# Load order, squares on ScalarE, four output buffers and pre-cast expert weights in an eight-core attention and expert kernel

**Profiler page.** The page is one execution under the profiler, slowest core; times in us unless marked ns, Lnnn a source line. Parts: engine busy times, 40 slices in busy tenths (PEclk is TensorE's granted clock), DMA queues, the critical chain, the costliest instruction groups (busy, mean ns, idle before and its releaser), DMA issues.

```text
span 2364.3 us, 45824 instructions; the slowest of 8 cores (2347.3 to 2364.3 us)
## 1 busy us (share of the span) xinstructions
PE 2049.5 (87%) x15712; PEld 998.3 (42%) x15712; DVE 1179.7 (50%) x2131; ACT 769.8 (33%) x1394; POOL 577.9 (24%) x748
## 2 busy tenths in 40 slices
PE   2489999999899884799999999999999976878776
PEld 1244444444444442344444444444444436742222
DVE  1367777787887773233333333333333233545555
ACT  1365445455454430211111111111020104645554
POOL 4133234234233232000000000000000112446554
PEclk9799999999999987899999999999999978978988
DMA  9812211212211239911010101010101089234443
GB/s 110 108 19 42 41 41 42 45 37 47 46 37 37 50 60 152 161 35 37 20 37 12 44 11 45 11 45 11 45 11 36 13 214 157 43 66 101 101 101 101
DMA packets 98255, 140.16 MB, mean 59 GB/s; under 512 B 10384, under 2 KB 49936, under 8 KB 98032
## 3 DMA queue, kind: packets, MB, share of 16 engines
q0 software_dynamic: 50640, 68.46, 20.1%
q1 hardware_dynamic: 47392, 68.77, 10.3%
HBM read 155.71 MB, written 42.47 MB: 84 GB/s over the span
## 4 chain that ended last, share of the span: by engine, by line
PE 64%; DVE 12%; issue 9%; DMA 9%; ACT 2%; POOL 2%; DVEq 1%; SPq 1%; ACTq 0%; POOLq 0%
PE PK L460 13%; PE PK L490 13%; PE PK L466 13%; PE PK L233 9%; DMA y<-OU 4%; PE PK L531 3%; PE PK L241 3%; DMA XP<-x 3%; DVE AM L715 3%; DVE BF L671 2%; DVE TS L727 2%; PE PK L517 2%; DVE SS L730 2%; PE PK L251 1%; DMA X2L<-x2d 1%
## 5 line engine op out<-in xcount | busy, mean ns | idle before, releaser
L1095 ACT ACTIVATE SL<-PK 128x512 bf16<-128x512 f32 (+1 forms) x176 | 105.1, 597 | 755.8 <-PE PK L460 755.8
L852 DVE TENSOR_TENSOR UB<-SL,PK 128x512 bf16<-128x512 bf16 (+1 forms) x176 | 120.9, 687 | 435.0 <-PE PK L466 435.0
L460 PE MATMUL PK<-H,W 128*128 128x512 bf16 (+1 forms) x1408 | 334.6, 381 | 1.6 <-DVE H L811 1.6
L466 PE MATMUL PK<-H,W 128*128 128x512 bf16 (+1 forms) x1408 | 333.2, 379 | 0.0
L490 PE MATMUL PK<-W,UB 128*128 128x512 bf16 x1408 | 306.6, 379 | 0.0
L466 PEld LDWEIGHTS PK<-H,W 128*128 128x128 bf16 (+1 forms) x1408 | 138.3, 98 | 166.5 <-issue 1.3
L490 PEld LDWEIGHTS PK<-W,UB 128*128 128x128 bf16 x1408 | 136.8, 98 | 165.7 <-issue 3.3
L460 PEld LDWEIGHTS PK<-H,W 128*128 128x128 bf16 (+1 forms) x1408 | 134.5, 98 | 158.3 <-issue 9.7
L1226 POOL TENSOR_TENSOR QT<-QR,EQ 128x512 bf16<-128x512 bf16 x64 | 73.6, 1150 | 515.1 <-ACT EQ L1031 515.1
L233 PE MATMUL PK<-HT,WQ 128*128 128x512 bf16 x512 | 138.2, 419 | 35.7 <-ACT UF L989 34.1
L251 PE MATMUL PK<-WO,OT 128*128 128x512 bf16 x512 | 126.8, 393 | 2.1 <-DVE permreg L752 1.3
(11 more groups left out here) (144 smaller groups left out, 3116.9 us busy)
## 6 DMA issues: line engine op xcount, KB each, us to landing
F<-f POOLq DMA_DIRECT2D x8, 2048.0 KB, 20.1
y<-OU SPq DMA_DIRECT2D x32, 512.0 KB, 4.2
W<-w POOLq DMA_DIRECT2D x10, 1024.0 KB, 48.3
XP<-x POOLq DMA_DIRECT2D x34, 256.0 KB, 4.9
x2d<-permreg SPq DMA_DIRECT2D x32, 256.0 KB, 2.1
xsd<-permreg SPq DMA_DIRECT2D x32, 256.0 KB, 2.4
X2L<-x2d SPq DMA_DIRECT2D x32, 256.0 KB, 3.2
XSL<-xsd SPq DMA_DIRECT2D x32, 256.0 KB, 2.8
```

The costliest lines, as they stand in the source:

```text
L460: i = e.matmul(PK[2 * (mc % 2)][0:rows, :], W1[:, kc, mc * 128:mc * 128 + rows], H2[t % 2][:, kc, :], start=(kc == 0), stop=(kc == NKC - 1))
L466: i = e.matmul(PK[2 * (mc % 2) + 1][0:rows, :], W2[:, kc, mc * 128:mc * 128 + rows], H2[t % 2][:, kc, :], start=(kc == 0), stop=(kc == NKC ...
L852: e.tensor_tensor(UB[0:rows, mc, :], SL[k % 2][0:rows, :], PK[2 * (mc % 2) + 1][0:rows, :], ALU.mult).then_inc(S["v_u"], 1)
L1095: e.activation(SL[k % 2][0:rows, :], PK[2 * (mc % 2)][0:rows, :], AF.Silu).then_inc(S["s_silu"], 1)
```

**Starting point.**

| what | value |
|---|---|
| time, median of 3 runs | 2367.89 us (2364.92 to 2378.57) |
| the profiled execution | 2365.85 us |
| its span, slowest core (the cores: 2347.3 to 2364.3) | 2364.3 us |
| TensorE busy | 2049.5 us (87%) |
| VectorE busy | 1179.7 us (50%) |
| ScalarE busy | 769.8 us (33%) |
| GpSimd busy | 577.9 us (24%) |
| GB/s moved by DMA in the first two of 40 equal slices | 110, 108 |
| 200 to 800 us: TensorE, VectorE, ScalarE busy | 547.1, 476.1, 292.7 us of 600 |
| 1100 to 1800 us: TensorE busy, granted clock | 700.0 us of 700, 1.00 |
| 1920 to 1980 us: TensorE busy, granted clock | 35.3 us of 60, 0.74 |
| 2100 to 2364 us: TensorE busy, granted clock | 201.6 us of 264, 0.87 |

**Reference program.**

```python
# attention half: gated linear attention, then a gated FFN
h = rmsnorm(x, g_attn)
q = l2norm(h @ Wq); k = l2norm(h @ Wk); v = h @ Wv     # 16 heads of 64
alpha = sigmoid(h @ Wg)
S = alpha_t * S + k_t v_t^T ; o_t = S q_t              # over 2048 tokens
x2 = x + o @ Wo
h = rmsnorm(x2, g_ffn)
y1 = layernorm(x + x2 + silu(h @ w1) * (h @ w2) @ w3)  # d_ff = 2736
# expert half: groups of 16 tokens, 16 experts x 4 slots
logits = group @ controller + tie
perm = logits == max over the experts (axis e)
sel = perm^T @ group
inner = relu(sel @ f1 + bias)
inter = inner @ f2
y = layernorm(y1 + perm @ inter)
```

**Patch.** Five parts.

1. At the start, constants go on SyncE's queue; on GpSimd's queue x blocks 0 to 3 come first (into eight different buffers for blocks 0 to 7), then weights in the order in which slots use them. The first block of v weights is split in halves. ScalarE squares four blocks of x instead of six before slot 0, and the later blocks one slot later.
2. The squares of q and k move from VectorE to ScalarE, each behind its copy out of PSUM.
3. Four output buffers instead of two; the two new ones lie in rows 0 to 3 of YR, free after output tile 3.
4. f1 and f2 are cast to bfloat16 into DRAM on GpSimd's queue in stage B (windows 0 to 3), and loaded into SBUF from there on SyncE's queue.
5. The relu of the expert layer moves from GpSimd's build of BD to an operation of its own on VectorE after the bias.

```diff
 # vector_A
-        for n in range(4):
-            xnorm(n)
-            hevict(n)
-        xnorm(4)
+        xnorm(0); xnorm(1); hevict(0); xnorm(2)
+        hevict(1); xnorm(3); hevict(2); hevict(3)
...
-            def sqq(h):
-                e.tensor_tensor(SQ[:, :], QR[h % 2][:, :], QR[h % 2][:, :], ALU.mult)
...
                 scan(2 * s + 1)
                 dqk(2 * s)
-                sqq(2 * s + 1)
+            if s + 4 < NS:
+                xnorm(s + 4)
...
-            if s + 5 < NS:
-                xnorm(s + 5)
 # scalar_A
-        e.wait_ge(S["d_const"], 16 * NCONST)
-        for n in range(6):
+        for n in range(4):
             xsq(n)
+        e.wait_ge(S["d_const"], 16 * NCONST)
...
                 qcopy(2 * s)
+                sqq(2 * s)
                 kcopy(2 * s)
                 expE(2 * s)
+                sqk(2 * s)
...
                 lnq(2 * s)
                 expE(2 * s + 1)
                 qcopy(2 * s + 1)
+                sqq(2 * s + 1)
                 lnk(2 * s)
                 kcopy(2 * s + 1)
+                sqk(2 * s + 1)
                 expqk(2 * s)
                 vcopy(0)
+                if s == 0:
+                    xsq(4)
...
-            if s + 6 < NS:
-                xsq(s + 6)
+            if s + 5 < NS:
+                xsq(s + 5)
 # gpsimd_A (constants now on SyncE's queue)
+        for n in range(4):
+            xpload(n)
         wload(WG, "Wg", "d_wg0", 0, 256)
-        wload(WQ, "Wq", "d_wq0", 0, 256)
-        wload(WK, "Wk", "d_wk0", 0, 256)
+        wload(WQ, "Wq", "d_wqk0", 0, 256)
+        wload(WK, "Wk", "d_wqk0", 0, 256)
+        wload(WV, "Wv", "d_wv", 0, 512)
+        xpload(4)
+        xpload(5)
...
+        wload(WV, "Wv", "d_wv1", 512, 1024)
         for b in range(1, 4):
             wload(WG, ...); wload(WQ, ...); wload(WK, ...)
+            if b == 1:
+                xpload(6)
+                xpload(7)
         wload(WO, "Wo", "d_wo", 0, 1024)
 # vector_C
-            e.tensor_tensor(OU[tt % 2][:, half * 512:(half + 1) * 512], PK[6 + half][:, :], ...)
+            e.tensor_tensor(outbuf(tt)[:, half * 512:(half + 1) * 512], PK[6 + half][:, :], ...)
+    def outbuf(tt):
+        return OUX[tt % 2 if tt < 4 else tt % 4]
 # gpsimd_B, windows 0 to 3
+        def f1stage(b):
+            e.dma_start(out=f1d[b], in_=dW["f1"]...[:, :, b * 1024:(b + 1) * 1024])
+        def f2stage(b):
+            e.dma_start(out=f2d[b], in_=dW["f2"][4 * b:4 * b + 4, :, :, :]...)
 # sync_prog
+            if t == NT - 1:
+                e.wait_ge(S["d_fd"], 16 * 8)
+                e.wait_ge(S["p_w2"], NT * FC)
+                f1load(0)
...
+        f1load(1)
+        e.wait_ge(S["p_sel"], 8)
+        f2load(0)
+        e.wait_ge(S["p_sel"], 24)
+        f2load(1)
+        e.wait_ge(S["p_f1"], 32)
+        f1load(2)
...
 # bias, and BD on GpSimd
+            e.tensor_scalar(IN[...], IN[...], 0.0, None, ALU.max)
-                e.tensor_scalar(BD[...], IN[...], 0.0, None, ALU.max)
+                e.tensor_copy(BD[...], IN[...])
```

More of the change, by code:

```diff
@@ L67, in build_nc @@
     y1d = nc.dram_tensor("y1d", [TOK, D], BF16, kind="Internal").ap()
+    f1d = nc.dram_tensor("f1d", [4, 128, NKC, 1024], BF16, kind="Internal").ap()
+    f2d = nc.dram_tensor("f2d", [4, 128, 8, D], BF16, kind="Internal").ap()
     dxt = dx.rearrange("s t d -> (s t) d")
@@ L162, in build_nc @@
     IB = [sbt("IB%d" % i, [128, D], BF16)[:, :] for i in range(12)] + [PREG[:, i * D:(i + 1) * D] for i in range(4)]
-    OU = [sbt("OU%d" % i, [128, D], F32) for i in range(2)]
+    OU = [sbt("OU%d" % i, [128, D], F32)[:, :] for i in range(2)]
     sc.close()
@@ L167, in build_nc @@
     F2v = [F2[i][:, :, :] for i in range(3)] + [F1c0.rearrange("p (j d) -> p j d", d=D)]
+    YRF = YR.bitcast(F32)
+    OUX = OU + [YRF[:, 2 * i:2 * i + 2, :].rearrange("p a d -> p (a d)") for i in range(2)]
     BD = [F1c1[:, i * 1024:(i + 1) * 1024].rearrange("p (j c) -> p j c", c=32) for i in range(2)]
@@ L174, in build_nc @@
     S = {n: top.enter_context(nc.semaphore(n)) for n in (
-        "d_const d_xp0 d_xp1 d_xw0 d_xw1 d_wg0 d_wg1 d_wg2 d_wg3 d_wq0 d_wq1 d_wq2 d_wq3 "
-        "d_wk0 d_wk1 d_wk2 d_wk3 d_wv d_wo d_s20 d_s21 d_ss0 d_ss1 "
+        "d_const d_xp0 d_xp1 d_xw0 d_xw1 d_wg0 d_wg1 d_wg2 d_wg3 d_wqk0 d_wqk1 d_wqk2 d_wqk3 "
+        "d_wv d_wv1 d_wo d_s20 d_s21 d_ss0 d_ss1 "
         "s_ss s_u s_sp s_E s_q s_k s_lq s_lk s_eq s_ek s_v s_o "
-        "v_xn v_ht v_min v_scan v_ref v_dif v_r2 v_d2 v_sq v_sk v_dq v_dk v_A v_kT v_t v_S v_S0 v_x2 "
+        "v_xn v_ht v_min v_scan v_ref v_dif v_r2 v_d2 s_sq s_sk v_dq v_dk v_A v_kT v_t v_S v_S0 v_x2 "
         "g_ra g_r g_q g_k g_xs v_r0 "
@@ L184, in build_nc @@
         "p_y1t v_y1t p_lg v_lg v_gm v_pm p_pt v_pt "
-        "d_yr d_yr7 d_xu0 d_xu1 d_xv0 d_xv1 d_rx d_f10 d_f11 d_f20 d_f21 d_f22 d_f23 d_ou0 d_ou1 "
-        "g_P p_sel v_sel s_sel p_f1 g_ms g_bh g_bd p_f2 v_ib s_ib d_pm d_px0 d_px1 d_px2 v_inn g_px p_sct v_oz v_cst v_cag g_c1 g_c2 g_crs s_out"
+        "d_yr d_yr7 d_xu0 d_xu1 d_xv0 d_xv1 d_rx d_fd d_f10 d_f11 d_f20 d_f21 d_f22 d_f23 d_ou0 d_ou1 d_ou2 d_ou3 "
+        "g_P v_bia p_sel v_sel s_sel p_f1 g_ms g_bh g_bd p_f2 v_ib s_ib d_pm d_px0 d_px1 d_px2 v_inn g_px p_sct v_oz v_cst v_cag g_c1 g_c2 g_crs s_out"
     ).split()}
-    NCONST = len(CN) + 4
+    NCONST = len(CN) + 3
     def xwbuf(n):
@@ L194, in xwsem, with xwcount, xbuf, xsem @@
         return ("d_xv0", "d_xv1", "d_xu0", "d_xu1")[n - NS + 4] if n >= NS - 4 else "d_xw%d" % (n % 2)
+    def xwcount(n):
+        return 32 if n >= NS - 4 else 16 * (n // 2 + 2)
+    def xbuf(n):
+        if n < 8:
+            return (XP[0][:, :], XP[1][:, :], XW[0], XW[1], X2[0], X2[1], XS[0], XS[1])[n]
+        return XP[n % 2][:, :]
+    def xsem(n):
+        return ("d_xp0", "d_xp1", "d_xw0", "d_xw1", "d_xu0", "d_xu1", "d_xv0", "d_xv1")[n] if n < 8 else "d_xp%d" % (n % 2)
+    def xcount(n):
+        return 16 if n < 8 else 16 * (n // 2 - 2)
     def hs(h):
         return slice(h * 64, (h + 1) * 64)
+    def outbuf(tt):
+        return OUX[tt % 2 if tt < 4 else tt % 4]
+    def outfree(tt):
+        if tt < 4:
+            return (S[outsem(tt)], 16) if tt >= 2 else None
+        return {0: (S["d_ou0"], 16 * (tt // 4 + 1)), 1: (S["d_ou1"], 16 * (tt // 4 + 1)),
+                2: (S["d_ou2"], 16 * (tt // 4 - 1)), 3: (S["d_ou3"], 16 * (tt // 4 - 1))}[tt % 4]
+    def outsem(tt):
+        return "d_ou%d" % (tt % 2 if tt < 4 else tt % 4)
     def tensor_A(e):
@@ L230, in fproj @@
                 if s < 4:
-                    e.wait_ge(S["d_%s%d" % (wsem, h // 2)], 16)
+                    e.wait_ge(S["d_%s%d" % (wsem, h // 2)], 16 if wsem == "wg" else 32)
                 for kc in range(NKC):
@@ L238, in vproj @@
                 if s == 0:
-                    e.wait_ge(S["d_wv"], 16)
+                    e.wait_ge(S["d_wv1" if half else "d_wv"], 16)
                 for kc in range(NKC):
@@ L247, in wout @@
                 if w == 0 and half == 0:
-                    e.wait_ge(S["d_wo"], 16)
+                    e.wait_ge(S["d_wo"], 32)
                 e.wait_ge(S["s_o"], 2 * w + 2)
@@ L324, in ssq @@
             def ssq(h):
-                e.wait_ge(S["v_sq"], h + 1)
+                e.wait_ge(S["s_sq"], h + 1)
                 if h > 0:
@@ L330, in ssk @@
             def ssk(h):
-                e.wait_ge(S["v_sk"], h + 1)
+                e.wait_ge(S["s_sk"], h + 1)
                 e.wait_ge(S["s_lq"], h + 1)
@@ L352, in tensor_A @@
                 e.wait_ge(S["s_u"], 2 * s + 1)
-                fproj(P0, WQ, "wq", 2 * j, "p_q")
+                fproj(P0, WQ, "wqk", 2 * j, "p_q")
                 e.wait_ge(S["s_u"], 2 * s + 2)
-                fproj(P1, WK, "wk", 2 * j, "p_k")
+                fproj(P1, WK, "wqk", 2 * j, "p_k")
             if wo:
@@ L369, in tensor_A @@
                 e.wait_ge(S["s_k"], 2 * s + 1)
-                fproj(P1, WQ, "wq", 2 * j + 1, "p_q")
+                fproj(P1, WQ, "wqk", 2 * j + 1, "p_q")
                 ssk(2 * s)
@@ L375, in tensor_A @@
                     e.wait_ge(S["s_q"], 2 * s + 1)
-                fproj(P0, WK, "wk", 2 * j + 1, "p_k")
+                fproj(P0, WK, "wqk", 2 * j + 1, "p_k")
             if gl:
@@ L630, in xnorm @@
                 e.wait_ge(S["p_x"], n - 1)
-            e.tensor_scalar(XN[n % 2][:, :], XP[n % 2][:, :], ST[:, n:n + 1], 32.0,
+            e.tensor_scalar(XN[n % 2][:, :], xbuf(n), ST[:, n:n + 1], 32.0,
                             ALU.mult, ALU.mult).then_inc(S["v_xn"], 1)
@@ L642, in vector_A @@
         e.wait_ge(S["v_r0"], 1)
-        for n in range(4):
-            xnorm(n)
-            hevict(n)
-        xnorm(4)
+        xnorm(0)
+        xnorm(1)
+        hevict(0)
+        xnorm(2)
+        hevict(1)
+        xnorm(3)
+        hevict(2)
+        hevict(3)
         for s in range(NSLOT):
@@ L747, in x2half @@
                 if half == 0:
-                    e.wait_ge(S[xwsem(w)], 16 if w >= NS - 4 else 16 * (w // 2 + 1))
```

(116 more changed lines are left out.)

19 lines of the change are left out of this document (removed).

**Predicted.** TensorE, busy throughout the gated FFN, left nothing to gain there; gains lay in the attention's head and steady part and the expert FFN. 2367.9 - 50 - 30 - 25 - 5 = 2258 us, stated as 2262, range 2215 to 2320 us.

**Outcome.** Change in run time: -5.4%.

The changed kernel took 2242.41 us (median of 4, 2237.95 to 2244.41) against 2366.4 us before: a ratio of 0.946, 95% interval 0.943 to 0.950. It became faster, inside the range that was given.

What follows compares the result with a forecast made beforehand.

Steps and rivals of the forecast that it cites:

- TensorE waits for VectorE's squares, 30 us to be had: Steady attention part: moving squares to ScalarE removes most of 43.5 us q waits, part returns behind an exponential; 30 us gained.
- Head of stage A, 50 us: Start of attention: first gate projection moves from 102.9 us to near 35 us; 50 us gained.
- My bound by the weights: Start of attention: weights, not TensorE, set slots 1 to 3; slot 3 needs about 10 MB, about 95 us at 110 GB/s.
- Stage C, 25 us by the buffers: Expert FFN: four output buffers remove VectorE's 63.6 us of store waits, but statistics and normalisation follow in the chain; 25 us gained.
- The seam between stages B and C, 5 us by bfloat16 weights: Between gated FFN and expert FFN: loading bfloat16 expert weights gives perhaps 5 us, the casts running in DRAM under B.
- The way to slower: Attention: k squares behind the scan's exponential hold TensorE 2.3 us for each of 64, 150 us; kernel ends near 2400 us.

**Why the prediction was right, and where its steps were not.**

**The main cause.** The largest single part of the gain is the move of the q and k squares to ScalarE. With the squares alone put back on VectorE the kernel took 2271.2 us, 54.5 us more than a kernel on the same chip that differs from the changed one only in the relu (2216.7 us). Measured the same way, one part undone at a time and against those 2216.7 us, the new start and x order are worth 45.6 us (2262.35 us without) and the four output buffers 38.0 us (2254.7 us without); the expert weights cast beforehand shorten the selection part by 16 us, and the relu's move gives nothing that shows. They add up to 154 us where 2364.6 - 2216.7 = 148 us were gained; the changed kernel itself shows only 124 us, because some or all cores run at a granted clock of 0.81 for 160 us of stage A. On a second chip the changed kernel had that stretch on four cores alone, and they ended stage A 23 us after a core at full clock in the same execution.

**TensorE waits for VectorE's squares, 30 us to be had: mechanism right, term mis-sized.** I took 43.5 us of the q waits, knocked off a part for k squares stuck behind the small exponential, and got 30. Undoing the move alone cost 54.5 us, and with it undone TensorE waited 31.5 us for the q squares and 23.2 us for the k squares in 660 us of stage A. In the changed kernel its wait for the q squares is gone. The k squares, which stand behind an exponential that waits for VectorE's scan (ScalarE still waits 105.6 us in 52 there), did not hold TensorE: the next q projection lies in between, and it waits 4.5 us in all before the k sums. The two wait rows, 57.6 us in 680 us of stage A, were simply the price, and the discount was wrong.

**Head of stage A, 50 us: the step failed, and the 45.6 us that the new start and x order are worth came near it by luck.** I took the start of the first projection from 102.9 to some 35 us. I read the projection at 102.9 us as that of slot 0, the one at 135.1 us as that of slot 2, and the 44.6 us load as that of x block 4 or 5. The timeline of the kernel before says otherwise, here TensorE's slots 0, 1 and 2:

```profile
43.76 5.52 PE L233 MATMUL PK<-HT,WG 128*128 128x512 bf16 x16 [1.58 <-DVE HT L636]
...
72.10 3.62 PE L233 MATMUL PK<-HT,WG 128*128 128x512 bf16 x16
102.90 3.25 PE L233 MATMUL PK<-HT,WQ 128*128 128x512 bf16 x8 [27.18 <-ACT UF L989]
```

Slot 0 began at 43.8 us; the projection at 102.9 us is slot 1's of q, and slot 3 began at 135 us. What stopped the kernel was slot 1, for 27 us: at the end of slot 0 ScalarE squares x block 6, whose load was queued behind all attention weights. The chain showed the load's 44.6 us from issue, not the idle time, which was 27. The changed kernel begins slot 0 later, at 50.5 us and not at 35, held by a small load of constants (last section). So the start is worth 24 to 25.5 us at the gate projection of slot 4 at equal clock (152.5 and 153.5 us with the old start, 128.0 to 128.5 with the new), 17.5 us in the recorded execution with its low clock. The new places of the x normalisation and the new load order bring 20 us more in the rest of stage A, which I had not seen; with the old ones TensorE waited 19.9 us for ScalarE's logarithm before the k sums, against 4.5 us. My bound by the weights (10 MB at 110 GB/s set slots 1 to 3) was wrong too: TensorE of the changed kernel waits for no weight in the first 140 us.

**Stage C, 25 us by the buffers: right in kind, low by a fifth to a third.** With two buffers put back alone the last part, from the first f2 matmul on, took 258.7 us, as before the change (260.0), against 227.7 us in the changed kernel: 31 us. The whole time was 38.0 us above the 2216.7 us. I had discounted the 63.6 us of waits for the statistics behind them; but those waits shrank along with the stores (GpSimd's wait for VectorE's statistics was 112.1 us with two buffers and 65.9 us with four).

**The seam between stages B and C, 5 us by bfloat16 weights: the gain was elsewhere.** TensorE's wait there for the last part of YR stayed (7.9 us before, 8.8 after). The gain of 16 to 20 us is inside the selection part, which shared its first 60 us with full DMA engines. The casts under stage B cost nothing that shows: stage B and the seam took 1021.8 us before and 1022.0 us after.

**The way to slower** (the k squares hold TensorE by 2.3 us each, 150 us) did not come.

**What was missing altogether** is the clock. At equal clock the parts are worth about 148 us, not the 110 us of my sum; the low clock took 23 to 27 us back and brought the time from about 2217 us, the very edge of my range (2215 to 2320 us), to 2242 us. That it came within 20 us of the forecast of 2262 us is thus partly luck: terms that were too small and a cost that was left out cancel.

**What to carry to other kernels.**

A long piece of DMA in the chain is measured from the issue of the load; before it is called a cost, read on the waiting engine's timeline how long that engine was idle, and which block it waited for. When an in-order engine prefetches for a later slot, a late load there stops work that doesn't need it: queue loads in order of use, and put the prefetch's consumer where its data is due. When TensorE becomes denser, look at the granted clock of every core in the same stretch: a kernel with one part undone is compared only with one at the same clock.

**What the runs showed of the hardware.**

The granted clock of 0.81 lies between TensorE's two levels (1.2 GHz would be 0.50 and 2.4 GHz 1.00). It was seen in profiles of kernels with the squares on ScalarE only, neither in the kernel before nor with the squares put back, and not in all of those: with two buffers, or with the relu moved back, all eight cores kept 1.00 through stage A. With the early start it holds from about 80 to 243 us. With the old order of loads and the old places of the x normalisation put back (first projection at 44 us, slot 4 at 154 us) cores 2 and 3 had it from 161 to 364 us, and cores 0 and 1 from 2056 us to the end, where their part from the first f2 matmul on took 232.1 and 234.9 us against 214.0 to 224.0 us on the other six. It ends though TensorE goes on being busy (on one such core 39.9 of 40 us from 240 to 280 us, at 0.98, and 39.5 of 40 us after that, at 1.00), and 700 us of stage B with TensorE busy throughout show 1.00. TensorE was busy 72 of the 80 us from 120 to 200 us in the kernel before and with the squares put back, and 76 of 80 us in the changed kernel on a core at 1.00; that a denser TensorE brings it isn't shown, as the kernel with the relu moved back was as dense and kept 1.00. Each of the nine long stretches seen came to both cores of a pair (0 and 1, 2 and 3, 4 and 5, 6 and 7), never to one alone. The Trainium skill, page TensorE: Matmul & The Clock Gate, section Part 1: The HAM clock gate, tells of a peak-current limit that takes a whole die to 13/16 (0.8125) once three of its cores run dense matmuls, and holds it while the load lasts. The level agrees. The rest doesn't fully: with the old order put back only cores 2 and 3 had it in stage A, in the kernel whose expert weights are cast on their way into SBUF only cores 6 and 7, and it let go under a load that went on. Core 5, then core 6 of that last kernel, same die, same execution:

```profile
120.00:200.00 80.00, 75.84 (x632) 37.47 (x633) 59.79 (x122) 54.25 (x103) 26.18 (x28) 1.00 0.18 31
```

```profile
120.00:200.00 80.00, 77.08 (x527) 35.55 (x535) 52.64 (x107) 48.38 (x91) 23.06 (x28) 0.81 0.18 31
```

The 16 KB bias load took 11.2 us from issue to landing on GpSimd's queue in the kernel before, and 32.0 us on SyncE's queue beside the x blocks and weights in the changed one. Since the first normalisation waits for all constants together, that small load, needed only in stage C, holds slot 0 back: GpSimd's first statistics start at 38.4 us, as it lands, 19.6 us after the last of the other constants, and the first projection follows at 50.5 us. The Trainium skill, page DMA: Bandwidth & Descriptors, section Queues, rings and completion order, says that a DMA engine takes turns between its queue rows packet by packet; the trace shows both queues busy then, not the turns. Leaving that load out of the first wait was not tried.
